# Flamingo cross-attention layer: another order of the first weight blocks, V1 multiplied unsplit, and VectorE alone making the early low halves

## The diff under test

The order of the first blocks becomes K0, V0, Q0, K1, Q1, V1, O0, K2, Q2, V2, O1, Q3 (K2 now lands and is multiplied ahead of Q2), all of them landing in quarters. V1 is multiplied unsplit, like V0. TensorE starts with 13 matmuls on constant data in place of 10, then multiplies half of K0 ahead of the row spread of `ln_weight`, and half of V0 ahead of the turning of x. O0, Q2, V2, O1 and Q3 are split in quarters, and VectorE makes all of their low halves; GpSimd begins to split with V3, and adds the mask to four blocks of the position bias first. The loads of the first position biases move back in the queue. From group 3 on TensorE's order is what it was.

```diff
--- before.py
+++ after.py
@@ -24,7 +24,7 @@
 EPS = 1e-5
 MASKED = -3e38
 LEAST_MAX = -1e38
-WARM_START = 10
+WARM_START = 13
 WARM_SPLIT = 1
 WARM_ROWS = 1
 
@@ -37,28 +37,35 @@
 
     units = [("K", 0), ("V", 0), ("Q", 0)]
     for g in range(1, LAST):
-        units += [("K", g), ("Q", g)] if g == 1 else [("Q", g), ("K", g)]
+        units += [("K", g), ("Q", g)] if g <= 2 else [("Q", g), ("K", g)]
         units += [("V", g), ("O", g - 1)]
     return units + [("L", LAST), ("Q", LAST), ("K", LAST), ("V", LAST), ("O", LAST - 1), ("F", 0)]
 
 
 UNITS = unit_order()
 INDEX = {unit: n for n, unit in enumerate(UNITS)}
-SPLITS = [unit for unit in UNITS[5:] if unit[0] not in "KL"]
+SPLITS = [unit for unit in UNITS[6:] if unit[0] not in "KL"]
 NTH = {unit: n for n, unit in enumerate(SPLITS)}
-FINE = ("V", 1), ("O", 0)
+FINE = ("O", 0), ("Q", 2), ("V", 2), ("O", 1), ("Q", 3)
 F = ("F", 0)
 L = ("L", LAST)
 
 
 def pieces(unit):
 
-    return 4 if unit in (("K", 0), *FINE) else 2 if INDEX[unit] < 12 else 1
+    return 4 if INDEX[unit] <= INDEX[FINE[-1]] else 1
 
 
 def steps(unit):
 
     return 4 if unit in FINE else 2
+
+
+def made_by_pool(unit, n):
+
+    if unit in FINE:
+        return False
+    return n == (0 if unit == ("O", LAST - 1) else 1) or unit == F
 
 
 def build_program():
@@ -240,11 +247,6 @@
             uses = sum(1 for v in range(slot, u + 1, RAW_SLOTS) if pieces(UNITS[v]) > n)
             engine.wait_ge(landed[slot][n], 16 * uses)
 
-        def made_by_pool(unit, n):
-            if unit in FINE:
-                return n % 2 == 1
-            return n == (0 if unit == ("O", LAST - 1) else 1) or unit == F
-
         def split_tiles(unit, n):
             at = slice(n * 4 // steps(unit), (n + 1) * 4 // steps(unit))
             slot = NTH[unit] % SPLIT_SLOTS
@@ -290,9 +292,13 @@
             for unit in UNITS:
                 load_unit(unit)
                 kind, g = unit
-                if unit == ("Q", 0):
+                if unit == ("K", 1):
                     load_pos(0)
-                if kind == "K" and g >= 1:
+                if unit == ("V", 1):
+                    load_pos(1)
+                if unit == ("Q", 2):
+                    load_pos(2)
+                if kind == "K" and g >= 3:
                     load_pos(g)
                 if unit == ("K", LAST):
                     sp.dma_start(scale_col[:, :], ffn_scale.partition_broadcast(P)).then_inc(scale_landed, 16)
@@ -321,12 +327,15 @@
                     pe.wait_ge(kT_copied, g)
                 project_turned(("K", g), k_bank, ctx_f32, k_done, some)
 
-            def project_first_values():
-                for c in range(C):
-                    wait_landed(pe, ("V", 0), c)
-                    end = nc.tensor.matmul(v_bank[:, :], ctx_f32[:, c, :], raw[:, INDEX["V", 0] % RAW_SLOTS, c, :],
+            def project_first_values(g, some):
+                if g == 1 and some[0] == 0:
+                    pe.wait_ge(v_copied, 1)
+                for c in some:
+                    wait_landed(pe, ("V", g), c)
+                    end = nc.tensor.matmul(v_bank[:, :], ctx_f32[:, c, :], raw[:, INDEX["V", g] % RAW_SLOTS, c, :],
                                            start=c == 0, stop=c == C - 1)
-                end.then_inc(v_done, 1)
+                if c == C - 1:
+                    end.then_inc(v_done, 1)
 
             def products(bank, rows, unit, parts, first, last, done):
                 slot = NTH[unit] % SPLIT_SLOTS
@@ -343,12 +352,12 @@
             def project_values(g, parts=range(C)):
                 if parts[0] == 0:
                     pe.wait_ge(v_copied, g)
-                if g == 1:
+                if g == 2:
                     pe.wait_ge(ctx_ready, 1)
                 products(v_bank, ctxT, ("V", g), parts, True, True, v_done)
 
             def project_queries(g, parts=range(C)):
-                if g == 2:
+                if g == 2 and parts[0] == 0:
                     pe.wait_ge(qT_copied, 2)
                     pe.wait_ge(xT_ready, 1)
                 if g >= 3:
@@ -413,15 +422,17 @@
 
             pe.wait_ge(warm_set, 1)
             keep_warm(WARM_START, score_bank)
+            pe.wait_ge(ctx_landed, 16)
+            project_keys(0, [0, 1])
             pe.wait_ge(ones_set, 2)
             pe.wait_ge(ln_landed, 16)
             nc.tensor.matmul(q_bank[:, :], ones_row[:, :], ln_row[:, :], start=True, stop=True).then_inc(ln_spread, 1)
-            pe.wait_ge(ctx_landed, 16)
-            project_keys(0)
+            project_keys(0, [2, 3])
+            project_first_values(0, [0, 1])
             pe.wait_ge(ident_landed, 16)
             pe.wait_ge(xn_ready, 1)
             turn(turn_bank, chunks(xn), x_turned)
-            project_first_values()
+            project_first_values(0, [2, 3])
             pe.wait_ge(xT_copied, 1)
             project_turned(("Q", 0), q_bank, xT_f32, q_done)
             project_keys(1, [0, 1])
@@ -429,14 +440,25 @@
             project_keys(1, [2, 3])
             pe.wait_ge(qT_copied, 1)
             project_turned(("Q", 1), q_bank, xT_f32, q_done)
+            project_first_values(1, [0, 1])
             turn_probs(0)
-            project_values(1, [0, 1])
+            project_first_values(1, [2])
             attend(0)
+            project_first_values(1, [3])
             scores(1)
-            project_values(1, [2, 3])
             project_out(0)
 
-            for g in range(2, LAST):
+            project_keys(2)
+            turn_probs(1)
+            project_queries(2)
+            attend(1)
+            turn_queries(2)
+            project_values(2, [0, 1])
+            scores(2)
+            project_values(2, [2, 3])
+            project_out(1)
+
+            for g in range(3, LAST):
                 project_queries(g)
                 project_keys(g, [0, 1])
                 turn_queries(g)
@@ -494,10 +516,10 @@
 
         @block.scalar
         def _(act):
-            def round_unit(unit):
+            def round_unit(unit, some=None):
                 if NTH[unit] >= SPLIT_SLOTS:
                     wait_multiplied(act, SPLITS[NTH[unit] - SPLIT_SLOTS])
-                for n in range(steps(unit)):
+                for n in range(steps(unit)) if some is None else some:
                     wait_landed(act, unit, (n + 1) * 4 // steps(unit) - 1)
                     landed_f32, hi, _ = split_tiles(unit, n)
                     nc.scalar.activation(hi, landed_f32, ACT.Copy).then_inc(hi_pieces, 1)
@@ -574,28 +596,44 @@
             act.wait_ge(gates_landed, 16)
             nc.scalar.activation(tanhs[:, :], gates[:, :], ACT.Tanh).then_inc(tanh_ready, 1)
             copy_values(0)
-            for g in range(1, G):
-                if g == 1:
-                    exps(0)
-                    copy_keys(1)
+            copy_keys(1)
+            exps(0)
+            round_unit(("O", 0), [0, 1])
+            attention_hi(0)
+            round_unit(("O", 0), [2, 3])
+            copy_values(1)
+            exps(1)
+            round_unit(("Q", 2))
+            copy_keys(2)
+            round_unit(("V", 2), [0, 1, 2])
+            copy_queries(2)
+            round_unit(("V", 2), [3])
+            attention_hi(1)
+            round_unit(("O", 1))
+            copy_values(2)
+            round_unit(("Q", 3), [0, 1])
+            exps(2)
+            round_unit(("Q", 3), [2, 3])
+            for g in range(3, G):
                 if g == LAST:
                     for c in range(HG):
                         center_last(c)
-                if g in (2, 3, LAST):
+                if g in (3, 4, LAST):
                     copy_queries(g)
                 round_unit(("V", g))
-                if g not in (1, 2, 3, LAST):
+                if g in (5, 6):
                     copy_queries(g)
-                if 1 < g < LAST:
+                if g in (3, 4):
+                    copy_keys(g)
+                    attention_hi(g - 1)
+                if g < LAST:
                     round_unit(("O", g - 1))
                 if g == LAST - 1:
                     mean_last(0)
                     mean_last(1)
-                if g > 1:
+                if g > 4:
                     copy_keys(g)
-                attention_hi(g - 1)
-                if g == 1:
-                    round_unit(("O", 0))
+                    attention_hi(g - 1)
                 if g == LAST - 1:
                     mean_last(2)
                     mean_last(3)
@@ -739,22 +777,49 @@
                                     ALU.subtract).then_inc(xT_ready, 1)
             copy_queries(0)
             bias_scores(0)
+            copy_queries(1)
             normalize_probs(0)
-            vector_lo(("V", 1), 0)
-            copy_queries(1)
-            vector_lo(("V", 1), 2)
-            for g in range(1, LAST):
-                if g > 1:
+            copy_turned_probs(0)
+            vector_lo(("O", 0), 0)
+            vector_lo(("O", 0), 1)
+            attention_lo(0)
```

(56 more changed lines are left out.)

## The computation

```python
# one batch element; B=8, S=128, D=512, H=32 heads of DH=128
def xattn(hidden, ctx, mask, position_bias, ln_weight, w_q, w_k, w_v, w_out):
    x = rmsnorm(hidden) * ln_weight
    q, k, v = x @ w_q.T, ctx @ w_k.T, ctx @ w_v.T          # weights [4096, 512] f32
    score = einsum('qhd,khd->hqk', q, k) + position_bias
    probs = softmax(where(mask, score, -inf)); probs = where(mask, probs, 0)
    attn = einsum('hqk,khd->qhd', probs, v).reshape(S, H * DH)
    return hidden + attn @ w_out.T                         # w_out [512, 4096]

x = x + tanh(g_xattn) * xattn(layernorm(x), ctx_4096, mask, ...)
x = x + tanh(g_ffn) * (layernorm(x) @ (weight * weight_scale).T + bias)   # weight [512, 512]
return x
```

## The kernel as it stood

| what | value |
|---|---|
| time, median of 3 (lowest to highest) | 146.21 us (145.79 to 146.78) |
| the profiled execution: its time / span of its slowest core | 146.38 us / 144.8 us |
| spans of the 8 cores | 142.2 to 144.8 us |
| busy: PE, DVE, ACT, POOL | 134.2, 88.8, 83.4, 75.6 us |
| bytes read from HBM | 37.57 MB |
| PE busy and granted TensorE clock, core 6, 5 to 10, 10 to 15, 15 to 20 us | 2.54, 5.00, 5.00 us; 0.88, 0.50, 0.93 |
| DMA rate of core 6, 20 to 100 us | 310 to 346 GB/s |
| PE start of the first half of a K block in the chain of waits: K5, K6 | 88.76 us, 103.40 us |
| VectorE busy, core 6, 30 to 50 us | 14.18 us |

### One profiled run, no edit

One profiled execution on the slowest core, in us unless ns is written; L12 is line 12 of the kernel. 1 busy time (PEld: TensorE's weight loads), 2 busy tenths in 40 slices (PEclk: granted clock), 3 DMA queues, 4 the chain that ended last, 5 costly groups with the idle time before them and its releaser, 6 DMA issues.

```text
span 144.8 us, 2814 instructions; the slowest of 8 cores (142.2 to 144.8 us)
## 1 busy us (share of the span) xinstructions
PE 134.2 (93%) x822; PEld 113.7 (79%) x822; DVE 88.8 (61%) x138; ACT 83.4 (58%) x174; POOL 75.6 (52%) x39
## 2 busy tenths in 40 slices
PE   4669999999979999999999999999999999888882
PEld 1139869997659987998899889987998889766872
DVE  1045111356863994299458948794476587994882
ACT  0420260193938955595496578466889496897020
POOL 0000033025892899089939399948580813676600
PEclk9975899999999999999999999999999999999999
DMA  2999999999999999999999999999999994000002
GB/s 74 157 306 280 303 346 355 341 341 311 319 326 310 338 343 329 330 331 374 319 346 335 350 319 357 345 348 299 296 304 161 293 339 188 7 0 5 0 2 72
DMA packets 9809, 38.02 MB, mean 262 GB/s; under 512 B 1473, under 2 KB 1857, under 8 KB 7106
## 3 DMA queue, kind: packets, MB, share of 16 engines
q1 hardware_dynamic: 9072, 37.23, 80.0%
q10 hardware_dynamic: 722, 0.61, 2.0%
HBM read 37.57 MB, written 0.26 MB: 261 GB/s over the span
## 4 chain that ended last, share of the span: by engine, by line
PE 78%; DVE 5%; DMA 4%; POOL 4%; issue 4%; ACT 1%; ACTq 1%; DVEq 0%; POOLq 0%
PE k_bank L313 22%; PE q_bank L313 5%; PE attn_bank L401 4%; DMA ln_row<-ln_weight 4%; PE score_bank L391 4%; POOL w_lo L833 4%; PE q_bank L335 4%; PE v_bank L335 4%; PE q_bank L337 4%; PE out_bank L335 4%; PE out_bank L338 4%; PE v_bank L337 4%; PE v_bank L338 4%; PE out_bank L337 4%; PE q_bank L338 4%
## 5 line engine op out<-in xcount | busy, mean ns | idle before, releaser
L833 POOL TENSOR_TENSOR w_lo<-raw,w_hi 128x1024 fp32r<-128x1024 f32 (+1 forms) x24 | 60.9, 2554 | 38.8 <-ACT w_hi L503 38.7
L633 DVE TENSOR_TENSOR w_lo<-raw,w_hi 128x1024 fp32r<-128x1024 f32 (+1 forms) x22 | 38.6, 1754 | 6.9 <-ACT w_hi L503 6.7
L503 ACT ACTIVATE w_hi<-raw 128x1024 fp32r<-128x1024 f32 (+1 forms) x46 | 42.1, 974 | 0.1
L313 PEld LDWEIGHTS k_bank<-ctx_f,raw 128*128 128x128 f32 x256 | 32.9, 206 | 1.8 <-issue 1.3
L313 PE MATMUL k_bank<-ctx_f,raw 128*128 128x128 f32 x256 | 33.8, 290 | 0.0
L528 ACT ACTIVATE probs<-masked_scores,neg_max 128x129 f32<-128x129 f32 x32 | 12.5, 393 | 24.4 <-DVE neg_max L657 24.4
L839 POOL TENSOR_TENSOR masked_pos<-pos,mask_add 128x512 f32<-128x512 f32 x8 | 10.3, 1286 | 21.3 <-DMA pos<-pos_bias 21.3
L335 PE MATMUL v_bank<-w_hi,ctxT_hi 128*128 128x512 f32 x28 | 12.2, 435 | 0.3 <-DVE w_lo L633 0.3
L335 PE MATMUL out_bank<-w_hi,attnT_hi 128*128 128x512 f32 x28 | 11.4, 407 | 0.2
L338 PE MATMUL out_bank<-w_hi,attnT_lo 128*128 128x512 f32 x28 | 11.1, 397 | 0.0
L338 PE MATMUL v_bank<-w_hi,ctxT_lo 128*128 128x512 f32 x28 | 11.1, 396 | 0.0
(11 more groups left out here) (122 smaller groups left out, 207.4 us busy)
## 6 DMA issues: line engine op xcount, KB each, us to landing
raw<-weights SPq DMA_DIRECT2D x21, 1024.0 KB, 20.1
raw<-weights SPq DMA_DIRECT2D x18, 512.0 KB, 15.2
raw<-weights SPq DMA_DIRECT2D x12, 256.0 KB, 14.0
pos<-pos_bias SPq DMA_DIRECT2D x8, 256.0 KB, 16.6
ctx_f<-ctx_T ACTq DMA_DIRECT2D x1, 256.0 KB, 6.1
x_sb<-x ACTq DMA_DIRECT2D x1, 256.0 KB, 7.7
bias_row<-ffn_bias SPq DMA_DIRECT2D x1, 256.0 KB, 19.8
out<-h SPq DMA_DIRECT2D x2, 128.0 KB, 1.7
```

Of the source, the lines that this page charges most:

```text
L313: end = nc.tensor.matmul(bank[:, n * P:(n + 1) * P], raw[:, INDEX[unit] % RAW_SLOTS, n, c * P:(c + 1) * P], tokens[:, c, :], start=c == 0, ...
L503: nc.scalar.activation(hi, landed_f32, ACT.Copy).then_inc(hi_pieces, 1)
L633: nc.vector.tensor_tensor(lo, landed_f32, hi.bitcast(F32), ALU.subtract).then_inc(lo_vector, 1)
L833: nc.gpsimd.tensor_tensor(lo, landed_f32, hi.bitcast(F32), ALU.subtract).then_inc(lo_pool, 1)
```

## Measured

Slower: a run takes 3.7% more time than it did.

The changed kernel takes 152.11 us (median of 4 runs) against 146.5 us before: ratio 1.0374, 95% interval 1.0327 to 1.042. It is 3.7% slower; a gain of 2.3% had been forecast.

The account below looks back on a forecast made before the run. TensorE was taken to bound the kernel nearly everywhere, busy 134.2 of 144.8 us. On the slowest core -2.5 - 1.0 - 2.1 + 0.7 + 1.3 = -3.6 us; predicted 142.8 us, range 140.9 to 145.2.

Parts of the forecast that it names:

- nothing changes from group 3 on: From group 3 on: TensorE's 14.64 us a group stays unchanged, so any gain or loss must arise before K3.
- The term for VectorE's waits in the head: Up to Q3's end: 13.8 us of quarters plus some 9 us of other work in 26 us, tight; 1.3 us lost.
- its other side: Head: quarters wait behind softmax steps, K0 waits for its pieces and the clock falls; about 147.5 us, slower 0.07.
- the fall of the clock at K0: Part of the other side, at the start: K0 waits for its pieces with the clock falling again.
- The term for the start: Before and in K0, slowest core: about 2.5 us of slow clock and 1 us of ln_weight wait saved.
- The two middle terms: Group 0's probabilities to K2: up to 2.1 us saved without GpSimd's quarters; V1 unsplit loses 0.7 us of TensorE time.

## Looking back

### Why the prediction was wrong

The forecast was 142.8 us, a gain of 3.6 us on the slowest core; the kernel became 3.7% slower, a loss of about 5.5 us. Below, the progress of a kernel is told by the start of the score matmuls of each group, as the median of the eight cores; in steady groups of the kernel before they follow each other by 14.65 us.

**The step that failed most: that nothing changes from group 3 on.** The prediction read TensorE's loop, which is unchanged from there, and its steady 14.64 us a group, and placed all gain and loss ahead of K3. But the diff also changes the order of VectorE and of ScalarE inside groups 3 and 4. VectorE makes its low half of V only after it has copied the turned probabilities, so it idles for TensorE and then works at the same time as GpSimd (2.93 us in place of 1.21 to 1.23); ScalarE copies K and rounds the attention before it rounds O, so that it idles for TensorE too and hands O and the next Q to GpSimd late. This is the main cause, shown from both sides: put into the kernel before, with nothing else changed, it made that kernel 3.3 us slower (149.34 against 146.03 us, ratio 1.0215, interval 1.0169 to 1.0261); taken out of the changed kernel it gave 3.3 us back (148.32 against 151.62 us, ratio to the kernel before 1.0157 in place of 1.0374). With VectorE's half of it alone put back nothing was gained that can be told (151.07 us, ratio 1.0367), as the wait moved from V to GpSimd's half of Q and to the copy of Q.

**The term for VectorE's waits in the head, 1.3 us, was too small.** VectorE's time was right in the sum: from the first quarter of O0 to the last of Q3 it was busy 20.7 of 26.1 us on core 3 of the changed kernel. It was wrong in the sequence. Before the second quarter of Q3 it had to add the bias, take the maxima, wait for ScalarE's exponentials and normalize; on that core TensorE idled 0.86 us for the last quarter of O1 and 2.31 us for that quarter of Q3, and 0.41 us in Q2 before. The step from the scores of group 2 to those of group 3 grew from 14.65 to 19.93 us; with the order of groups 3 and 4 put back it was still 18.13, 3.5 us too long, and with Q3's quarters taken ahead of the softmax as well 17.12 us. That last edit was worth about 1.2 us of time (ratio 1.0077 after 1.0157), less than the 3 us of waits it was aimed at. The prediction had named this as its other side, each quarter waiting behind a softmax step, at about 147.5 us, but gave 0.07 to a slower kernel; the waits for the softmax came, the fall of the clock at K0 did not. That VectorE makes the quarters alone is at most a part of it: with GpSimd making half of them the kernel took 153.5 us, of which about 2.8 us at most are due to where its mask addition stood, and the step to group 3 was 18.67 us, 1.3 less.

**The term for the start, 3.5 us, did not reach the end.** It was right that the clock would stay up without the wait for the ln_weight row: with the new start alone in the kernel before, the granted clock was 1.00 between 5 and 20 us on every core and K0's weights loaded in 192 ns each, where core 6 had 0.50 between 10 and 15 and 333 ns. It was wrong that this is worth its time at the end. With that start alone the kernel's ratio was 0.9974 (0.994 to 1.0008), no difference that can be told. On the latest core 1.9 us had arrived at the scores of group 0, as TensorE waited for V0 and Q0 to land (0.99, 0.22 and 0.71 us on core 3), and 0.4 us at the scores of group 2, as it waited for the low halves of V1 in between (1.12 us for GpSimd's on core 6). A sign of it stood in the trace before: core 5 started the scores of group 0 at 21.60 us, 3.95 us ahead of core 6, but was 2.83 us ahead at the scores of group 1 and 2.5 us at the end (142.3 against 144.8). The slow clock itself was not on core 6 alone: core 1, the second longest with 144.0 us, loaded K0's weights in 333 ns each (median to 13 us) like core 6, and not in 192 like core 5, though the windows show clock 1.00 for it.

**The two middle terms, 2.1 us gained without GpSimd's quarters and 0.7 us lost by V1 unsplit, fit as a sum and are not shown one by one.** The changed kernel starts the scores of group 2 at 47.83 us against 49.84, 2.0 us ahead; 0.6 of these the new start has alone, which leaves 1.4 for both terms, as forecast. No run has them apart. A quarter of V1 takes 0.86 us unsplit (33.91 to 34.77 on core 3), so 3.4 for the block, against 2.8 for twelve products at 0.235: about 0.6 us, an estimate. The 2.1 us taken for one quarter of GpSimd held time in which VectorE subtracted too: in the run that gave GpSimd half of the quarters back, its ten took 1.35 us in the median.

Added up, the three failed steps (3.3 us for nothing, 3.5 for 1.3, and 0.4 to 0.6 of gain for 3.5) make 8.4 to 8.6 of the 9.1 us between forecast and measurement. It is an estimate, as it adds what single runs showed.

**What stays open.** With both orders put back and Q3 freed the kernel is still 0.8% (about 1.2 us) slower than before, though it is 1.6 us ahead at the scores of group 2 (48.22 us, median). ScalarE then waits 1.0 and 0.9 us for V3 and O2 to land. In the changed kernel, whose pieces that run has, the head's blocks land in quarters (12,401 packets against 9,809), and the mean rate of the eight cores from 30 to 45 us is 310 GB/s against 320; over the first 45 us 12.9 MB have come against 13.2, or about 1 us of data. That the quarters cause it is only argued: no run changed the pieces alone, and the loads may as well be issued later.

### What to carry to other kernels

Read a diff engine by engine, and to its last loop: VectorE, only 62% busy, and ScalarE, 55%, set the pace of two groups once some of their steps stood behind a wait for the engine that they feed. Work that feeds the bottleneck and waits for nobody goes ahead of a step that waits for the bottleneck, and this has to hold for every engine of the chain at once: with VectorE's order alone put right, the wait only moved. A gain in start-up counts only as far as the data and the low halves are there: compare it with their times before adding it to the sum, and look whether a core that started early in the trace also ended early.

### What the runs showed of the hardware

- VectorE and GpSimd hold each other up when both subtract in SBUF. The low half of V4 took VectorE 2.93 us with GpSimd at work, 1.21 us a moment later for O3. GpSimd's instruction ran from 79.36 to 81.72 us; 1.21 us more are 82.93, and VectorE's ended at 82.80. The other way round, GpSimd's half of O3, begun at 84.44 while VectorE's ran to 85.20, took 3.02 us and not 2.36. By the Trainium skill, page "SBUF — State Buffer", section "SBUF: two separate sides", the pair of ports that the two share is an exclusive lock held for a whole instruction, not a split of bandwidth. The trace agrees: V4's half ends within 0.13 us of where the lock puts it.
- The clock can fall after an idle stretch in the middle of the kernel as well, and need not. On core 0 of the changed kernel TensorE idled 2.34 us up to 56.20; after that the granted clock was 0.65 and 0.50 for about 3 us, and the products of Q3 came every 0.43 us instead of 0.235. On core 3 the wait was 2.31 us, and its products stayed at 0.235 us. Timeline of TensorE and windows of core 0:

```profile
56.20 0.47 PE L344 MATMUL q_bank<-w_hi,xT_hi 128*128 128x512 f32 x1 [2.34 <-DVE w_lo L671]
...
58.56 0.63 PE L344 MATMUL q_bank<-w_hi,xT_hi 128*128 128x512 f32 x1
58.99 0.63 PE L346 MATMUL q_bank<-w_lo,xT_hi 128*128 128x512 f32 x1
```

```profile
56.00:58.00 2.00, 1.80 (x5) 1.50 (x6) 1.26 (x3) 0.00 (x0) 0.00 (x0) 0.65 0.93 303
58.00:60.00 2.00, 2.00 (x6) 1.52 (x6) 0.00 (x0) 0.00 (x0) 0.00 (x0) 0.50 1.08 348
60.00:62.00 2.00, 2.00 (x20) 2.00 (x19) 0.00 (x0) 1.80 (x3) 0.00 (x0) 1.00 0.98 320
```
